# Two narrow-head attentions: SyncE's transfers in another order, a prologue laid out anew, and products for two key tiles in one visit

**Profiler page.** How to read it: one execution, slowest core, us unless ns; L and a number is a source line. 1 busy time by engine, 2 the same in 40 slices (tenths; PEclk the granted TensorE clock), 3 DMA queues, 4 the chain that set the end, 5 groups by cost and what they waited for, 6 DMA issues and landing times. The chain is left out here.

```text
span 3461.2 us, 43464 instructions
## 1 busy us (share of the span) xinstructions
PE 2923.6 (84%) x15120; PEld 1706.6 (49%) x15172; DVE 1542.2 (45%) x3802; ACT 1170.5 (34%) x2231; POOL 863.0 (25%) x723
## 2 busy tenths in 40 slices
PE   6988887589888779993899999955979898978998
PEld 3444443123233269992233333334845555557997
DVE  2122236767667431115767667644155454432111
ACT  2121132144445523220244434531234343432332
POOL 0000002322120123333212120012345454533332
PEclk9999998699899979996799999966989999988998
DMA  3000000533333069983323332151220000017997
GB/s 106 0 0 0 0 7 29 78 50 54 52 59 47 22 216 325 315 249 91 54 41 57 50 59 33 20 205 59 31 82 3 4 1 1 1 45 258 322 324 220
DMA packets 225818, 309.00 MB, mean 89 GB/s; under 512 B 32881, under 2 KB 176139, under 8 KB 225611
## 3 DMA queue, kind: packets, MB, share of 16 engines
q1 hardware_dynamic: 205114, 272.79, 29.2%
q0 software_dynamic: 20496, 33.57, 4.2%
HBM read 258.97 MB, written 46.66 MB: 88 GB/s over the span
## 5 line engine op out<-in xcount | busy, mean ns | idle before, releaser
L1370 DVE CUSTOM_DVE_ANT_0 PS<-PS,L2a_biasq 128x512 f32<-128x512 f32 x512 | 346.4, 711 | 159.5 <-PE PS L1187 159.5
L1373 DVE TENSOR_REDUCE L1a_mx<-PS 128x1 f32<-128x512 f32 x512 | 328.1, 684 | 122.9 <-PE PS L1187 119.6
L1307 ACT ACTIVATE L2a_ex<-PS 128x1024 f32<-128x1024 f32 x256 | 261.4, 1025 | 325.0 <-PE PS L1243 314.9
L1307 ACT ACTIVATE L1a_ex<-PS 128x1024 f32<-128x1024 f32 x256 | 255.0, 1023 | 302.5 <-PE PS L1240 301.7
L3175 POOL TENSOR_SCALAR L3a_sm<-L3a_sm,L3a_rs 128x128 f32<-128x128 f32 (+3 forms) x256 | 273.3, 1089 | 241.7 <-DVE L3a_rs L3386 241.7
L1240 PE MATMUL PS<-L2a_qst,L2a_kst 99*128 99x512 bf16 x512 | 200.3, 391 | 28.8 <-DMA L2a_qst<-L2a_nT 25.8
L1187 PE MATMUL PS<-L1a_kst,L1a_qst 96*128 96x512 bf16 x512 | 192.6, 413 | 30.6 <-DMA L1a_qst<-L1a_q_parts 29.3
L1187 PE MATMUL PS<-L2a_kst,L2a_qst 96*128 96x512 bf16 x512 | 185.6, 403 | 30.3 <-DMA L2a_qst<-L2a_q_parts 28.0
L1240 PE MATMUL PS<-L1a_qst,L1a_kst 99*128 99x512 bf16 x512 | 161.2, 399 | 47.4 <-DMA L1a_qst<-L1a_nT 47.1
L1243 PE MATMUL PS<-L2a_biask,identb 128*128 128x512 bf16 x460 | 179.3, 390 | 0.0
L1913 ACT ACTIVATE L1f_hT<-PS,L1f_b 128x128 f32<-128x128 f32 x312 | 89.3, 368 | 221.7 <-PE PS L1871 221.7
(11 more groups left out here) (556 smaller groups left out, 4975.6 us busy)
## 6 DMA issues: line engine op xcount, KB each, us to landing
L1f_w<-in_L_ffn_w_dram SPq DMA_DIRECT2D x78, 1024.0 KB, 8.3
L3f_w<-in_L_ffn_expert_w_dram SPq DMA_DIRECT2D x78, 1024.0 KB, 7.8
L1a_kst<-L1a_k_parts SPq DMA_DIRECT2D x96, 128.0 KB, 5.2
L2a_kst<-L2a_k_parts SPq DMA_DIRECT2D x96, 128.0 KB, 5.1
L2f_w<-in_L_ffn_fc1s_dram SPq DMA_DIRECT2D x8, 1024.0 KB
L2f_w<-in_L_ffn_fc2s_dram SPq DMA_DIRECT2D x8, 1024.0 KB
L1a_k_parts<-L1a_parts SPq DMA_DIRECT2D x8, 768.0 KB, 4.0
L1a_qst<-L1a_q_parts SPq DMA_DIRECT2D x96, 64.0 KB, 5.4
```

Of the source, the lines that this page charges most:

```text
L1307: act.activation(ex[:, n % NE, :], scores[w % 2], ACT.Exp, scale=scale).then_inc(s_exp, 1)
L1370: ins = dve.tensor_tensor_reduce(o, o, biasq[:, q, half * 512:(half + 1) * 512], 1.0, -3e38, ALU.add, ALU.max, mx[:, q, h, half:half + 1])
L1373: ins = dve.reduce_max(mx[:, q, h, half:half + 1], o, AX.X)
```

**Timings so far.**

| what | value |
|---|---|
| time, median of 3 runs | 3467.8 us (3457.25 to 3470.24) |
| profiled execution: time; span | 3462.93 us; 3461.2 us |
| attention of layer 1: first transfer; first and last scores for the exponential (L1240) start at | 576.19 us; 658.5 and 1183.7 us |
| attention of layer 2: the same | 1570.30 us; 1669.3 and 2262.9 us |
| TensorE busy, granted clock, from 860 to 960 us | 84.39 of 100 us, 0.90 |
| TensorE busy, granted clock, from 1769 to 1869 us | 96.00 of 100 us, 1.00 |
| VectorE busy in the same two stretches | 66.00 and 73.71 us |
| ScalarE busy in the same two stretches | 45.97 and 45.96 us |

**Computes.**

```python
# layer 1 (layer 2 alike, without biases, with scale 1/4 and a 512 x 1024 mask shared by batches and heads)
xn = _layernorm(x)
qh, kh, vh = heads(xn @ Wq.T + bq), heads(ctx @ Wk.T + bk), heads(ctx @ Wv.T + bv)
scores = jnp.einsum('bhqd,bhkd->bhqk', qh, kh) / 16
attn = jax.nn.softmax(scores, axis=-1)
out = jnp.einsum('bhqk,bhkd->bhqd', attn, vh)
x = x + (out.transpose(0, 2, 1, 3).reshape(B, S, 256) @ Wo.T + bo)
# layer 2: masked = where(mask, logits, -1e9); a row with no key left gives 0
```

**Change tried.** SyncE: a store is waited for by the stacks that read it alone, keys and queries are stacked apart, slots whose group isn't 1 stack for slot s+3 before they take the sums, and the inverses are cut in two, taking sums and bringing inverses, with the latter just ahead of the negated maxima. Prologue: the ones come by one transfer from a small row instead of GpSimd's fill; layer 2 has a second buffer for its first batch (in ex) and makes its bias after the value projections. Pipeline: one visit in four units does both key tiles (8 products), the scalar copy of the sums stands at unit 2 instead of 4, the inversion at unit 6 instead of 8, the query projections of the next batch three units earlier. The arithmetic is the same.

```diff
@@ head_attention: places in the pipeline
-        script += [(start + 4 + f, 2, ("xT", b, f)) for f in range(DT)] + [(start + 14 + m, 2, ("q", b, m)) for m in range(DT)]
+        script += [(start + 4 + f, 2, ("xT", b, f)) for f in range(DT)] + [(start + 11 + m, 2, ("q", b, m)) for m in range(DT)]
...
-        script.append((UNITS * (s + 1) + (8 if s < SLOTS - 1 else 4), 2, ("invert", s)))
+        script.append((UNITS * (s + 1) + (6 if s < SLOTS - 1 else 4), 2, ("invert", s)))
         for u in range(4):
-            for kk in range(2):
-                visits[UNITS * s + 4 * u + 5 + 2 * kk] = (s, u, kk)
+            visits[UNITS * s + 4 * u + 5] = (s, u)
@@ buffers
+    USES = [n if n < 2 else 0 if masked else n % 2 for n in range(3 * B)]
...
+        row1 = sb(c, pre + "row1", [P, SK], BF16)
+        whole = [(kf[:, 0, :], parts[:, 0, :, :]),
+                 (ex[:, 2, :], ex[:, 4:6, :].rearrange("p e n -> p (e n)").bitcast(BF16)[:, 0:3 * SK].rearrange("p (i n) -> p i n", i=3)) if masked
+                 else (kf[:, 1, :], parts[:, 1, :, :])]
@@ sync, ahead of the loop
-                for n in range(3):
-                    store(n)
-                all_stored(0)
-                stack(0)
+                store(0)
+                stack_keys(0)
+                store(1)
+                sp.wait_ge(zeroed, 3)
+                sp.dma_start(kst[ROWS:ROWS + 3, :, :], row1[0:3, None, :].broadcast_to([3, H, SK])).then_inc(ones_in, 16)
+                store(2)
+                stack_queries(0)
+                stack_keys(1)
+                stack_queries(1)
...
-                for s in range(1, G):
-                    stack(s)
                 negated(0)
-                sp.wait_ge(zeroed, 2)
+                for s in range(2, G):
+                    stack_keys(s)
+                    stack_queries(s)
@@ sync, the loop
                 for s in range(SLOTS - 1):
                     b, g = s // G, s % G
+                    if g != 1 and s and s + G - 1 < SLOTS:
+                        stack_keys(s + G - 1)
+                        stack_queries(s + G - 1)
                     if g == 1 and b + 1 < B:
                         store(3 * (b + 1) + 1)
+                        store(3 * (b + 1) + 2)
                     if s:
-                        inverses(s - 1)
+                        take_sums(s - 1)
                     if g == 0 and b + 1 < B:
                         store(3 * (b + 1))
                     if g == 1 and b + 1 < B:
-                        store(3 * (b + 1) + 2)
-                        all_stored(b + 1)
-                    if 1 <= s and s + G - 1 < SLOTS:
-                        stack(s + G - 1)
+                        stack_keys(s + G - 1)
+                        stack_queries(s + G - 1)
+                    if s:
+                        bring_inverses(s - 1)
                     negated(s + 1)
@@ gpsimd
                 pool.memset(rb[:], 0.0).then_inc(zeroed, 1)
+                pool.memset(row1[:], 1.0).then_inc(zeroed, 1)
+                pool.wait_ge(zeroed, 3)
                 split(pool, 1, chain)
-                pool.memset(kst[ROWS:P, :, :], 1.0).then_inc(made, 1)
@@ tensor
-                def products(s, u, kk):
+                def products(s, u):
...
+                    for kk in range(2):
+                        kt = 2 * u + kk
+                        for j in range(4):
+                            mm = pe.matmul(O[32 * j:32 * j + CW, :], v[:, g, kt, j, :], ex[:, (4 * u + j) % NE, kk * 512:(kk + 1) * 512],
+                                           start=(kt == 0), stop=(kt == KT - 1), skip_group_check=True)
+                    mm.then_inc(pv_s, 1)
@@ scalar
-                    if s and n == 4:
+                    if s and n == 2:
                         take(s - 1)
@@ vector (and TensorE's turning of the mask, alike): moved from ahead of the first projection
                 def empty(j):
                     if j[0] == "stats":
+                        if masked:
+                            dve.wait_ge(mask_in, 16)
+                            dve.tensor_scalar(biasq[:], mraw[:], BIG, -BIG, ALU.mult, ALU.add).then_inc(mk_s, 1)
+                            dve.tensor_reduce(any_[:], mraw[:], AX.X, ALU.max).then_inc(mk_s, 1)
+                            for kt in range(KT):
+                                dve.wait_ge(mk_full, kt + 1)
+                                dve.tensor_copy(biask[:, kt, :], PS[:, 4 + kt % 4, :].bitcast(BF16)[:, 0:S]).then_inc(mk_s, 1)
+                            dve.wait_ge(mk_s, 2 + KT)
                         stats(1)
```

More of the change, by code:

```diff
@@ L924, in head_attention @@
     NE = 8
-    NB = 1 if masked else 2
+    USES = [n if n < 2 else 0 if masked else n % 2 for n in range(3 * B)]
     passed = K["passed"]
@@ L974, in head_attention @@
         xn = sb(c, pre + "xn", [P, QT, D]); xT = sb(c, pre + "xT", [P, DT, S])
-        kf = sb(c, pre + "kf", [P, NB, SK]); parts = sb(c, pre + "parts", [P, NB, 3, SK], BF16)
+        kf = sb(c, pre + "kf", [P, 1 if masked else 2, SK]); parts = sb(c, pre + "parts", [P, 1 if masked else 2, 3, SK], BF16)
+        row1 = sb(c, pre + "row1", [P, SK], BF16)
         mx = sb(c, pre + "mx", [P, QT, 4, 2]); nm = sb(c, pre + "nm", [P, QT, 4]); nr = sb(c, pre + "nr", [P, QT, 4])
@@ L990, in head_attention @@
             "scores_full", "exp_done", "products_done", "products_taken", "mask_full", "mask_done", "split_by_pool", "inverse_in", "attention_ready", "sums_in", "inverse_out"))
-        inv_s = sem(pre + "inverse_ready")
+        inv_s, ones_in = sem(pre + "inverse_ready"), sem(pre + "ones_in")
         stacked = [sem(pre + "stacked%d" % g) for g in range(G)]
@@ L1002, in parts_of, with buffers, user_before, wait_stored @@
             return (pparts_s if by_pool(chunk) else dparts_s), sum(by_pool(n) == by_pool(chunk) for n in range(chunk + 1))
+        def buffers(chunk):
+            return whole[USES[chunk]]
+        def user_before(chunk):
+            return max([n for n in range(chunk) if USES[n] == USES[chunk]], default=None)
+        def wait_stored(eng, chunk):
+            eng.wait_ge(stored[chunk % 2], 16 * (chunk // 2 + 1))
         def rows_of(b):
@@ L1007, in split @@
         def split(eng, chunk, chain):
-            buf = chunk % NB
             V.wait_done(eng, 0, at[chunk_jobs(chunk)[1]])
-            if chunk >= NB:
-                eng.wait_ge(stored[(chunk - NB) % 2], 16 * ((chunk - NB) // 2 + 1))
-            f, hi, mid, lo = kf[:, buf, :], parts[:, buf, 0, :], parts[:, buf, 1, :], parts[:, buf, 2, :]
+            if user_before(chunk) is not None:
+                wait_stored(eng, user_before(chunk))
+            f, three = buffers(chunk)
+            hi, mid, lo = three[:, 0, :], three[:, 1, :], three[:, 2, :]
             chain.mark(eng.tensor_copy(hi, f))
@@ L1033, in store, with stack_keys @@
                     if n < 2:
-                        dst, src = kdram[rows, :].rearrange("(i m p) n -> m p i n", m=DT, p=P)[n], parts[:, chunk % NB, :, :]
+                        dst, src = kdram[rows, :].rearrange("(i m p) n -> m p i n", m=DT, p=P)[n], buffers(chunk)[1]
                     else:
                         dst = qdram[rows, :].rearrange("(i m p) n -> p (i m) n", m=DT, p=P)
-                        src = parts[:, chunk % NB, :, :].rearrange("p i (m n) -> p (i m) n", m=DT)
+                        src = buffers(chunk)[1].rearrange("p i (m n) -> p (i m) n", m=DT)
                     sp.dma_start(dst, src).then_inc(stored[chunk % 2], 16)
[L1040 to L1045, removed]
+                def stack_keys(s):
                     b, g = s // G, s % G
+                    wait_stored(sp, 3 * b + g // 2)
                     if b:
@@ L1049, in stack, with stack_queries @@
                     for r, (i, j) in enumerate(TERMS):
-                        k0, q0 = b * 3 * D + j * D + g * 4 * HD, b * 3 * D + i * D + g * 4 * HD
+                        k0 = b * 3 * D + j * D + g * 4 * HD
                         sp.dma_start(kst[HD * r:HD * (r + 1), 4 * g:4 * g + 4, :],
                                      kdram[k0:k0 + 4 * HD, :].rearrange("(h d) n -> d h n", d=HD)).then_inc(stacked[g], 16)
+                def stack_queries(s):
+                    b, g = s // G, s % G
+                    wait_stored(sp, 3 * b + 2)
+                    if b:
+                        sp.wait_ge(s_full, UNITS * (s - G + 1))
+                    for r, (i, j) in enumerate(TERMS):
+                        q0 = b * 3 * D + i * D + g * 4 * HD
                         sp.dma_start(qst[HD * r:HD * (r + 1), 4 * g:4 * g + 4, :],
@@ L1060, in negated, with take_sums @@
                         sp.dma_start(qst[ROWS + i:ROWS + i + 1, 4 * g:4 * g + 4, :], nT[4 * i:4 * i + 4, :]).then_inc(nin_s, 16)
-                def inverses(s):
-                    e = s % 2
-                    row = 0 if e else HD
+                def take_sums(s):
+                    e, row = s % 2, 0 if s % 2 else HD
```

(46 more changed lines are left out.)

**Outcome.** Faster: a run takes 2.4% less time than it did.

The changed kernel takes 3382.64 us (median of 4, 3375.04 to 3384.12) against 3466.13 us before: 0.9758 of it, 95% interval 0.9734 to 0.9782. The forecast was 3375 us, 3345 to 3405.

A forecast was written before the change was run, and what follows sets the result against it. TensorE was taken to set the pace in both pipelines, with the prologues on the path; 60 us from its wait plus 15 and 25 from the prologues, less 7 held back, off 3467.8 gave 3375 us, range 3345 to 3405.

The forecast's parts named there:

- TensorE sets the pace; its wait for the negated maxima is 72.9 us, of which 60 come back.: Both pipelines: TensorE, busy 84 to 96 of 100 us, mostly waits for the negated maxima; 60 of 72.9 us return.
- the 7 us kept back for new waits: Pipeline slots: 7 us held back from the 100 us gain, for slots where a new wait replaces the old one.
- Grouping the products leaves TensorE's work as it is; I count nothing for it.: Pipelines: one visit of some 2.2 us for grouped products is within what other engines' buffers cover; counted as nothing.
- The strongest way to the other side: Pipelines: longer visits and SyncE's query-store wait ahead of the sums starve VectorE, 4 us in 32 slots, 128 us; 3495 us.
- The new order puts the stacks early, so the negated maxima find an empty queue.: SyncE's loop: stacks start three slots in four, so the negated maxima no longer queue behind twelve stack transfers.
- Layer 1's prologue gives 15 us, and layer 2's 25.: Prologues: no GpSimd fill and fewer stacks ahead give 15 us; fill, second buffer, earlier keys and projection give 25 net.
- The sum: Whole kernel: 60 + 15 + 25 = 100 us off 3467.8, less 7 us kept back.

**Why the range held and half of the sum did not.**

**The main cause.** Two gains and one loss make up the 83.5 us. Both attentions reach their first scores sooner: the prologues went from 82.3 to 61.9 us and from 99.0 to 69.8 us, 49.6 us together. The pipelines would have become 72.8 us shorter, from 1118.8 to 1046.0 us in both layers: so it is in a kernel with the products back in two visits and nothing else altered, which took 3342.5 us. Grouping the products for two key tiles in one visit gave 41.9 us of that back, so that 30.9 us were left. Of the 72.8 us, 45.5 came already with SyncE's loop in its old order, keys and queries stacked apart, and the sums, the inversion and the query projections at their old places (3376.1 us in all). That loop differs from the one before only in the stacks. No kernel had the old prologue with keys and queries stacked apart, so that the 45.5 us come of the stacks is argued and not shown.

**"TensorE sets the pace; its wait for the negated maxima is 72.9 us, of which 60 come back."** The wait did go, from 72.9 to 7.4 us. Without the grouping the pipelines gave back 72.8 us, more than the 60 counted: TensorE idled 51.3 us less in them, and its busy time fell by 21.5 us, at a granted clock of 0.97 and 0.99 against 0.94 and 0.97. With the grouping they gave 30.9 us, and a new wait of 59.9 us (14.6 before) stood ahead of the transposes of the negated maxima. With two visits this wait is 26.3 us. So 33.6 us of it come with the grouping, and the 11.7 us by which 26.3 exceeds 14.6 come with the rest of the change; the 7 us kept back for new waits were of that size. What the step left out is how little room VectorE has beside TensorE. The busy shares, 84 to 96% against 66 to 74%, seem to leave much, but in a stretch of layer 1 with nothing but scores, maxima and products VectorE takes eight row maxima in four units, 5.08 us of the 5.66 with two visits, and every pause that TensorE's order imposes on it beyond that lengthens the stretch. Moving the transposes one unit later, with the products grouped, only moved the wait: TensorE idled 82.8 us in both pipelines against 83.0, and the time was 3389.7 us.

**"Grouping the products leaves TensorE's work as it is; I count nothing for it."** This is the step that failed: the term put at nothing cost 41.9 us of the pipelines and 40.1 us of the time. A visit of 16 matmuls took 1.92 us against twice 1.07, so TensorE itself gained 0.2 us a visit. But the buffers did not cover the visit: VectorE has no scores to reduce meanwhile, and idled 0.92 to 1.03 us in each long visit against 0.30 us in each short one, so that four units of layer 1 took 5.95 us and not 5.66. And the visit that used to stand between a slot's last maxima and the transposes was gone, so that TensorE came to the transposes while VectorE was still at the negation or at the reduction behind it, which frees a bank: the wait was 1.27 us at the least instead of 0.26 us. In layer 2 the loss lies in this second part, as the stretches between got faster by the grouping (four units took 7.19 against 7.44 us). With two visits the granted clock in layer 1's pipeline rose from 0.95 to 0.97.

**The strongest way to the other side** that the forecast named was this mechanism, longer visits that starve VectorE, at 4 us a slot. It is real, at 40 us over 32 slots, 1.25 us a slot, a third of the price named. The other half of it, SyncE's wait for the query store ahead of the sums, cost nothing that shows: with the products in two visits the new order was 12 us faster than the old one.

**"The new order puts the stacks early, so the negated maxima find an empty queue."** True of the rows, but not needed. With SyncE's loop in its old order and the rest of the change kept, the wait stayed at 10.3 us and the time was 3390.0 us. With the new prologue, and with keys and queries stacked apart, each behind the stores that it reads, as the only difference in the loop, the wait was 38.9 us; with the earlier copy, inversion and query projections added it was 10.7 us. Without the grouping the order is worth some 12 us (3354.8 against 3342.5 us, with intervals that just touch).

**"Layer 1's prologue gives 15 us, and layer 2's 25."** Right in mechanism, and low in size: they gave 20.4 and 29.2 us. Layer 1's first maxima start 36.6 us after the first transfer, 53.5 before, 16.9 us sooner, and the first negated maxima, no longer behind the stacks of two groups, reached TensorE 3.2 us after their issue instead of 6.6. With GpSimd's fill put back alone the prologues grew by 10.5 and 12.0 us and the kernel took 3411.0 us; the cast took 12.95 us again. The Trainium skill (SBUF — State Buffer, section "SBUF: two separate sides") says that VectorE and GpSimd contend for one pair of ports that goes to one of them for a whole instruction, and that a VectorE instruction with two SBUF inputs is held up only by one of GpSimd that reads SBUF. Both halves agree with the trace: the cast waited out the fill and ended 0.55 us after it, and the subtraction of two tiles took its usual 1.22 us beside it.

**The sum.** The forecast was 100 us less 7 held back; 83.5 were measured. The prologues gave 9.6 us more than the 40 counted and the pipelines, but for the grouping, 12.8 us more than the 60 counted; the grouping took 41.9 us where nothing was counted. That the range of 3345 to 3405 us held the 3382.6 us is in part luck: the two gains that were counted too low covered half of the loss that wasn't counted. Without that loss the time was 3342.5 us, outside the range.

**What to carry to other kernels.**

Grouping work on one engine saves its own switching but starves the engine that it feeds; count the buffers between them in time, here the three PSUM banks that hold scores for VectorE against a visit of 1.92 us. How much room the fed engine has is read from one repeated stretch (its period, and each engine's busy and idle time in it), not from busy shares of the whole. Where a change has several parts, the part that loses can be as large as half the total: one kernel with each part put back shows it. Without it, 30.9 us for a wait of 60.5 us looks as if the wait had been worth little; it was the grouping that hid its worth.

**What the runs showed that was not expected.**

A late engine costs TensorE twice. In the changed kernel a slot of group 0 has GpSimd splitting keys while VectorE negates, and five small instructions that take 1.0 us alone (632.20 to 633.22 us, ahead of the pipeline) take 4.7 us. In order of time:

```profile
795.99 1.28 DVE L1368 TENSOR_TENSOR L1a_nsp<-L1a_nm 128x16 bf16<-128x16 f32 x1
797.18 1.04 POOL L1025 CAST L1a_parts<-L1a_kf 128x1024 bf16<-128x1024 f32 x1
797.30 0.94 DVE L1369 TENSOR_TENSOR L1a_nr<-L1a_nm,L1a_nsp 128x16 f32<-128x16 f32 x1
798.29 2.14 POOL L1027 TENSOR_TENSOR L1a_kf<-L1a_kf,L1a_parts 128x1024 f32<-128x1024 f32 x1
...
798.49 1.98 DVE L1371 TENSOR_TENSOR L1a_nsp<-L1a_nr,L1a_nsp 128x16 bf16<-128x16 f32 x1
...
801.12 0.59 PE L1220 MATMUL PS<-identb,L1a_nsp 128*12 128x128 bf16 x4 [4.94 <-DVE L1a_mx L1410]
801.72 3.78 PE L1239 MATMUL PS<-L1a_xT,L1a_wq 128*128 128x512 f32 x4
...
806.51 1.88 PE L1239 MATMUL PS<-L1a_xT,L1a_wq 128*128 128x512 f32 x4
```

The same four matmuls take 3.78 us behind that wait and 1.88 us a little later. Windows over the wait and the stretch behind it (start:end, length, then busy us and count of TensorE, its weight loads, VectorE, ScalarE and GpSimd, then granted clock, share and rate of the DMA engines) name the reason:

```profile
796.00:801.10 5.10, 0.18 (x1) 0.00 (x0) 5.00 (x6) 0.75 (x1) 4.96 (x4) 0.81 0.00 0
801.10:805.20 4.10, 4.07 (x8) 1.63 (x9) 1.48 (x3) 0.00 (x0) 2.56 (x2) 0.50 0.01 2
```

After 4.9 us without a matmul the granted clock is 0.50, 1.2 of 2.4 GHz, and the wait of 4.9 us has cost another 1.9 us on these four matmuls alone. The Trainium skill (TensorE: Matmul & The Clock Gate, section "HAM oscillation — how this bites in real kernels") warns of pauses for data that send the array back to its lower clock in the middle of a kernel; the trace agrees. No kernel was run in which only the overlap of GpSimd's split and the negation was removed, so its share of the 59.9 us is not shown. Nor is it settled why, in the one slot compared, the next scores start 12.1 us after the first of twelve transfers of two kinds in turn, and 10.7 us after it with six and six: the runs show the sum, not the mechanism.
